# Moving the last quad's context copies from ScalarE to VectorE in a fused four-layer kernel

## The diff under test

The two copies of the last quad's contexts from `bank_ctx` to `ctx_sb` leave ScalarE's list and go to VectorE's, ahead of the division of the last contexts; they wait for the same semaphores and count up the same one. The four scalings on ScalarE, which stood in the order 3, 1, 0, 2, are made in the order 0, 1, 2, 3.

```diff
@@ ScalarE
-            def copy_last_ctx(half):
-                first, end = half * 2 * P, (half + 1) * 2 * P
-                act.wait_ge(s_ctxt, QUADS - 1)
-                copy(ctx_sb[:, first:end], bank_ctx[:, first:end])._wait_ge(s_pv, QUADS).then_inc(s_cx, 1)
-
...
-            exp(37); exp(38); copy_spectral(7); exp(39); scale_w(3); scale_w(1); scale_w(0); scale_w(2)
-            gelu_table(); copy_last_ctx(0); copy_last_ctx(1); copy_power(0); copy_ctx_back(0)
+            exp(37); exp(38); copy_spectral(7); exp(39); scale_w(0); scale_w(1); scale_w(2); scale_w(3)
+            gelu_table(); copy_power(0); copy_ctx_back(0)
...
@@ VectorE
+            def copy_last_ctx(half):
+                first, end = half * 2 * P, (half + 1) * 2 * P
+                dve.wait_ge(s_ctxt, QUADS - 1)
+                v.tensor_copy(ctx_sb[:, first:end], bank_ctx[:, first:end])._wait_ge(s_pv, QUADS).then_inc(s_cx, 1)
+
...
-            last_ctx_recip(0); last_ctx_norm(0)
+            copy_last_ctx(0); copy_last_ctx(1); last_ctx_recip(0); last_ctx_norm(0)
```

## What the kernel has to compute

```python
x = _layernorm(x + _L0_attn_ref(x, W_DKV, W_UK, W_UV, W_UQ, W_O))    # 16 heads of 8, causal softmax, ctx @ W_O
x = _layernorm(x + _L0_ffn_ref(x, U1, V1, b1, U2, V2, b2))           # low-rank MLP with gelu
x = _layernorm(x + _L1_attn_ref(x, W_A, W_B, W_C))                   # linear recurrence over the sequence
x = _layernorm(x + _L1_ffn_ref(x, w_gate, w_up, w_down))             # gated MLP, integer weights, silu

# inside _L1_attn_ref: each matrix is divided by its spectral norm (10 power iterations)
A, Bw, C = (_spectral_normalize(W) for W in (W_A, W_B, W_C))
xb = jnp.einsum('bti,hi->bth', x, Bw)
h = h @ A.T + xb_t                                                   # for each token, from h = 0
ys = jnp.einsum('bth,oh->bto', hs, C)
```

## The kernel as it stood

| what | value |
|---|---|
| median of 3 runs | 101.28 us (101.11 to 101.57) |
| profiled execution, its own time | 101.42 us |
| its span (first to last instruction, slowest core, core 0) | 99.9 us |
| spans of the eight cores | 98.2 to 99.9 us |
| mean granted TensorE clock | 1.000 on core 0; 0.983 on cores 5 and 6 |
| busy: PE / DVE / ACT / POOL | 92% / 68% / 53% / 45% |
| chain that ended last, by engine | PE 60%, POOL 17%, DVE 6%, ACT 5%, issue 5%, DMA 3% |

### Profiler output for the unedited kernel

The page is one execution under the profiler, slowest core; times in us unless marked ns, Lnnn a source line. Parts: engine busy times, 40 slices in busy tenths (PEclk is TensorE's granted clock), DMA queues, the critical chain, the costliest instruction groups (busy, mean ns, idle before and its releaser), DMA issues.

```text
span 99.9 us, 2428 instructions; the slowest of 8 cores (98.2 to 99.9 us)
## 1 busy us (share of the span) xinstructions
PE 91.5 (92%) x807; PEld 61.2 (61%) x807; DVE 68.2 (68%) x213; ACT 53.3 (53%) x126; POOL 45.0 (45%) x106
## 2 busy tenths in 40 slices
PE   4899989999999999999999777999999999999950
PEld 1352253755767545344354346878879999999940
DVE  3855969997857989998224003896456799876861
ACT  3116655473457858978978496117866710323300
POOL 6400995010895869998987400350233002223230
PEclk9999999999999999999999999999999999999999
DMA  1450375333000000000300000000000000000001
GB/s 13 138 166 24 95 116 67 42 93 150 2 3 8 0 2 5 0 8 1 80 7 0 0 0 0 7 0 0 0 0 7 0 3 0 0 0 7 26 26 53
DMA packets 2787, 2.86 MB, mean 29 GB/s; under 512 B 856, under 2 KB 2232, under 8 KB 2776
## 3 DMA queue, kind: packets, MB, share of 16 engines
q1 hardware_dynamic: 2344, 2.06, 9.3%
q0 software_dynamic: 288, 0.40, 2.0%
q10 hardware_dynamic: 144, 0.26, 0.8%
HBM read 1.64 MB, written 0.26 MB: 19 GB/s over the span
## 4 chain that ended last, share of the span: by engine, by line
PE 60%; POOL 17%; DVE 6%; ACT 5%; issue 5%; DMA 3%; POOLq 1%; ACTq 0%
POOL scales L470 7%; PE bank_s L1196 5%; POOL probs L487 5%; PE bank_s L1157 4%; POOL nrm L459 3%; PE bank_misc L900 3%; DMA w<-w_in 3%; PE bank_s L822 3%; PE bank_s L1206 3%; PE bank_misc L1196 2%; PE bank_s L1113 2%; PE bank_s L958 2%; PE bank_s L1096 2%; PE bank_misc L1142 2%; PE bank_s L832 2%
## 5 line engine op out<-in xcount | busy, mean ns | idle before, releaser
L577 ACT ACTIVATE probs<-bank_s 128x512 f32<-128x512 f32 x40 | 21.7, 597 | 5.3 <-PE bank_s L1011 1.9
L496 POOL TENSOR_TENSOR rstd<-var_eps,minus_half 128x1 f32<-128x1 f32 x16 | 8.8, 551 | 32.3 <-DVE var_eps L755 32.1
L695 DVE TENSOR_REDUCE row_max<-bank_s 128x4 f32<-128x512 f32 x16 | 10.6, 686 | 2.4 <-PE bank_s L980 2.4
L693 DVE TENSOR_REDUCE row_max<-bank_s 128x1 f32<-128x512 f32 x16 | 10.4, 684 | 1.3 <-PE bank_s L980 1.3
L1022 PE MATMUL bank_ctx<-probs,v_aug 128*9 128x512 f32 (+3 forms) x128 | 11.0, 434 | 0.1
L758 DVE TENSOR_SCALAR xn<-bank_s,mv,rstd 128x128 f32<-128x128 f32 x16 | 6.5, 407 | 2.3 <-POOL rstd L496 2.2
L487 POOL TENSOR_SCALAR_AFFINE_SELECT probs<-probs 128x512 f32<-128x512 f32 x12 | 7.5, 632 | 1.3 <-ACT probs L577 1.3
L979 PE MATMUL bank_s<-causal_x,ident_x 64*128 64x256 bf16 (+1 forms) x40 | 7.7, 251 | 0.0
L470 POOL TENSOR_SCALAR scales<-scales,eps_scaled,nrm 3x1 f32<-3x1 f32 x20 | 6.7, 335 | 1.6
L749 DVE BATCH_NORM_STATS2 stats<-bank_s 128x6 f32<-128x128 f32 x16 | 4.7, 296 | 3.5 <-PE bank_s L1106 2.9
L613 ACT ACTIVATE hid<-bank_s,b 128x128 f32<-128x128 f32 x16 | 4.5, 376 | 4.8 <-PE bank_s L1157 4.8
(11 more groups left out here) (210 smaller groups left out, 233.0 us busy)
## 6 DMA issues: line engine op xcount, KB each, us to landing
wi<-wi_in SPq DMA_DIRECT2D x1, 576.0 KB, 4.6
wabc<-wabc_in SPq DMA_DIRECT2D x1, 384.0 KB, 3.4
qk<-parts SPq DMA_DIRECT2D x6, 64.0 KB
qk<-parts POOLq DMA_DIRECT2D x6, 64.0 KB, 4.2
xT<-xT_in ACTq DMA_DIRECT2D x1, 256.0 KB, 3.6
out<-xn SPq DMA_DIRECT2D x4, 64.0 KB, 1.6
qk<-max_rows SPq DMA_DIRECT2D x12, 2.0 KB
w<-w_in SPq DMA_DIRECT2D x1, 80.0 KB, 3.2
```

What stands on the lines that cost most here:

```text
L496: nc.gpsimd.tensor_tensor(rstd[:, stage, i:i + 1], var_eps[:, stage, i:i + 1], minus_half[:, :], ALU.pow)._wait_ge(s_eps[stage], i + 1).th ...
L577: nc.scalar.activation(prob_tile(n, kind, pp, u), bank_s2[:, k % 3, :], ACT.Exp, scale=SCALE)._wait_ge(s_s2, k + 1).then_inc(s_exp, 1)
L693: best = v.tensor_reduce(row_max[:, n, FIRST_MAX + 3, pp, u:u + 1], scores, AX_X, ALU.max)
L695: best = v.tensor_reduce(row_max[:, n, 0:THIRDS + 1, pp, u], scores.rearrange("p (t c) -> p t c", c=P), AX_X, ALU.max)
```

## Timing with the edit

The edit saved 1.1% of the run time.

The changed kernel takes 100.24 us against 101.50 us for the kernel before, measured beside each other; the ratio is 0.9885, with a 95% interval of 0.9862 to 0.9907, so it is 1.2% faster (about 1.17 us by the ratio, interval 0.94 to 1.40). The slowest core of its profiled execution is core 4, with a span of 98.6 us.

A forecast was written before the change was run, and what follows sets the result against it. The prediction took a chain through ScalarE to bound the kernel where the change acts, with TensorE and VectorE waiting. Both branches moving together gave 101.28 - 1.24 = 100.04 us; predicted 100.05, range 99.65 to 100.6.

The forecast's parts named there:

- The term of the sum: First transpose of the last contexts: starts at about 59.34 instead of 60.58 us, 1.24 us earlier, TensorE's idle time.
- The copies' price on VectorE: Context copies on VectorE: about 0.43 us for 256 elements against 0.32 on ScalarE, both hidden behind the residual matmuls.
- The second branch: Copy of the first power on ScalarE, awaited by TensorE's next powers: at about 60.25 instead of 61.50, 1.25 us earlier.
- The order of the scalings: Scalings on ScalarE in natural order: both matrices of the first power ready before 58.4 us, at no cost.
- The strongest way to be wrong: TensorE throttled in the last 40 us, twice a 0.983 clock's loss (1.4 us), no gain: 102.6 us; held unlikely.

## Review

### Why the prediction was right

**The outcome and its cause.** The kernel became 1.2% faster (ratio 0.9885, interval 0.9862 to 0.9907; 100.24 us against 101.50), because the copies of the last quad's contexts no longer stand behind the gelu table's load in ScalarE's list. That load and the dummy activation that brings it about (1.28 + 0.20 us) held ScalarE from 58.76 to 60.25 us, while TensorE was through with its residual matmuls at 59.34 and next in its list stood the transposes of these contexts. The stretch from the first residual matmul to the first matmul with the output weights shrank from 4.52 to 3.16 us. Moving the load alone behind the copies, with these left on ScalarE, gave a ratio of 0.9864 (0.9839 to 0.9889) and a stretch of 3.07 us, as much as the change or a little more: the load's place, not the engine, set the time.

**The term of the sum.** I had read the gain from the 1.24 us for which TensorE's matmuls idled ahead of the first transpose. The trace shows 1.36, by the stretch. The 0.12 us more come from the end that I took for the residual matmuls: 59.34 is the modelled end of a pipelined group, and the next group can begin ahead of it. In the changed kernel the residual group runs by its row from 58.26 to 59.42, and the transposes begin at 59.26. The start-to-start distance, 2.40 us before and 1.00 after, would have been the better measure. Of these 1.40 us, 0.04 are lost again behind the transposes (2.12 us from there to the output weights before, 2.16 after). The times, 1.17 us with an interval of 0.94 to 1.40, hold both figures and can't tell them apart; that 1.24 lies nearer to them than 1.36 does is no merit of the term.

**The copies' price on VectorE.** I had put them at about 0.43 us each, hidden behind the residual matmuls. They took 0.42 us each and overlap, 0.76 for both, and ran from 58.40 to 59.16, inside the residual matmuls (58.26 to 59.42). VectorE had been idle for 3.31 us before them, so nothing was pushed aside. The 0.32 us that I set against this for ScalarE is half of a row in which two copies overlap; like for like a copy takes 0.37 us there, and both take 0.64. The Trainium skill, in "VectorE: DVE Perf Modes", section "The TRN2 errata — SBUF-src ops pay a fixed extra latency per instruction", gives a copy from PSUM to SBUF on VectorE as 120 cycles and the elements of a partition divided by an acceleration factor, at 0.96 GHz; with a factor of one that is, as an estimate, 0.39 us for 256 elements, and the trace's 0.42 is a little more.

**The second branch.** I had said that ScalarE, rid of the contexts, would be free for the copy of the first power at about 60.25 instead of 61.50, so that this second branch moves as far as the first. It did: the copy started at 60.24, which counted from the first residual matmul is 1.34 us earlier. But in the kernel before it was not the load that held this copy directly. ScalarE idled for 0.70 us ahead of it until TensorE had made its input, and TensorE had that product in its list behind the first transpose, which waited for the contexts: there was one chain. (The matrices that the product reads were scaled by 58.73, so a place ahead of the transposes in TensorE's list may be a further way; no run tried it.) The load becomes a limit of its own once the contexts are early. That the second branch is real is seen with the copies put ahead of the load on ScalarE: the transposes started as early as in the changed kernel (1.00 us behind the first residual matmul), yet the load then held the copy of the first power until 60.70, TensorE waited 0.56 us for it, and the stretch was 3.70 us instead of 3.16 (ratio 0.9929, interval 0.9904 to 0.9955). Taking the copies off ScalarE avoids this, as the load can go ahead at once. What the load still costs in the changed kernel is 0.09 us: the copy of the first power starts directly behind it, and with the load moved behind the contexts the stretch was 3.07 us. The load itself takes 1.28 us in the rows. The Trainium skill, in "ScalarE: Activation LUTs", section "What ACT_TABLE_LOAD costs", gives about 1283 ns for it, with which the trace agrees, and adds a drain of about 1380 ns. That drain does not show in these rows, where the load starts 0.02 us behind the last scaling and the dummy activation 0.01 us behind the load.

**The order of the scalings.** I had said that it costs nothing, and gave it no term in the sum. By itself it gave a ratio of 1.000 (0.9988 to 1.0012), and the copies moved without it gave 0.988 (0.9860 to 0.9899), the whole gain. Its use is another, read from the lists and not from a run: the first power reads wn[0] and wn[1] but waits for two scalings only, and in the old order wn[0] came third. While the contexts' copies followed the scalings on ScalarE, TensorE's wait for those copies covered this; once they are on VectorE, the count of two must itself mean wn[0] and wn[1].

**The strongest way to be wrong.** I had named a throttled tail: with its pause gone, TensorE would run the last 40 us at a mean clock of 0.983 or less, and pay for it. That price did not come. The 296 matmuls behind the stretch took 37.20 us before, at a granted clock of 1.00, and 37.18 us after, at 0.98. And this 0.98 on core 4 is no slower matmul: the clock fell only in the last 1.6 us, in which there is no matmul (window and length, busy us and count of PE first, granted clock third from the end).

```profile
61.42:97.00 35.58, 33.11 (x296) 30.77 (x294) 27.22 (x112) 13.54 (x43) 8.80 (x16) 1.00 0.02 6
97.00:98.60 1.60, 0.00 (x0) 0.00 (x0) 0.00 (x0) 0.00 (x0) 0.00 (x0) 0.57 0.24 71
```

The 0.983 that I took from cores 5 and 6 of the kernel before was no tail either: both were granted 0.57 or 0.58 from 32 to 36 us, and 1.00 in all that followed the stretch.

### What to carry to other kernels

When an engine idles on a short copy, look at what stands ahead of that copy in its engine's list; here a table load for a function needed microseconds later cost 1.45 us (4.52 us against 3.07 with the load moved), nearly its full 1.28 + 0.20. Such a load can move into an idle stretch behind the urgent work, or the urgent work can move to an idle engine. Count every instruction behind the load that someone waits for, since putting one ahead of it delays the next (here by 0.54 us). And when an instruction leaves an engine, look for waits that were covered only by the order of that engine's list: they need their own count or a new order.

### What the runs showed of the hardware

I had not expected the clock to fall where both kernels run the same instructions, far ahead of the change. Windows of the changed kernel, core 4 (the column before the DMA share is the granted clock):

```profile
28.00:31.00 3.00, 3.00 (x35) 2.11 (x34) 1.76 (x4) 2.34 (x6) 2.30 (x5) 1.00 0.04 6
32.00:36.00 4.00, 4.00 (x31) 1.42 (x28) 2.24 (x5) 1.87 (x6) 1.99 (x5) 0.57 0.01 1
```

And core 0 in the same execution:

```profile
28.00:31.00 3.00, 3.00 (x30) 2.08 (x29) 1.35 (x3) 1.75 (x5) 2.28 (x6) 1.00 0.00 0
32.00:36.00 4.00, 4.00 (x51) 2.13 (x51) 3.57 (x8) 2.88 (x8) 2.79 (x8) 1.00 0.00 1
```

Core 4 drops to about the lower level of 1.2 GHz for most of these 4 us and the profile has 31 matmuls there against 51 on core 0, although TensorE was busy for all of the 3 us from 28 to 31 on both. Five of the eight cores do so here (31 to 41 matmuls, against 50 or 51 on the other three) and two in the profile before. Over the timed runs of the changed kernel that the ratio uses, cores with a mean clock below 0.985 had a span of 98.27 us and those at 0.995 or more one of 97.68 us on average, a difference of 0.59 us, half as large as the change's 1.17. Which cores fall, and why, no run here tells.
